# A one-core Perceiver layer: the state-space part's first chain placed in attention's batches 10 to 15, and a rewritten passage between its two halves

## The chip, the cores and the metric

The kernel runs on one core of one Trainium2 chip. The metric is the device time of one execution in microseconds (us), smaller is better. It is given as the median of the runs shown. Beside them one execution was taken by the hardware profiler, and all rows of this text are from it.

## The reference, cut to what matters

Three residual blocks follow each other on x of 16 x 64 x 512: a cross-attention over a context of 1601 rows per batch, a two-state recurrence with gates, and a small mixture of prototypes. The change touches the first two.

```python
x = x + xattn(layernorm(x), ctx)        # 16 heads of 32, keys and values from ctx; the mask-free mem part only
x = x + ssm(layernorm(x))
x = x + ffn(layernorm(x))

# ssm(x):
proj = x @ W_in.T                       # gate 1024, value_raw 1024, params 32 heads x 2
value = silu(dw_bias + causal_conv4(value_raw, dw_weight))
dt = clip(softplus(params[..., 0] + dt_bias), 1e-4, 0.1)
kd = 0.5 * sigmoid(params[..., 1])
bc = (value @ W_bc.T).reshape(B, T, H, 4, N);  bc = bc / (norm(bc) + 1e-8)   # Bz, Bx, Cz, Cx
# for each time step t, with A = exp(A_log):
S = 1 / (1 + dt*kd + dt*dt*A)
z = S * (z - dt*A*s + dt * Bz*u);  s = s + dt*z + dt * Bx*u
y = Cz.z + Cx.s
out = ((y + skip*value) * silu(gate)) @ W_out.T
```

(In the reference's attention the context serves as both of the concatenated parts, so each key stands twice and the softmax over one copy gives the same.)

## The kernel before, in words

Each engine has its own program, written in the order in which it is to run, and semaphores tie them together. Nothing is reordered at run time: an instruction that waits holds all that stand behind it on its engine.

**Attention** runs over 16 batches (`b`) of 13 key tiles each (`kt`, a "step"). In a step TensorE computes the scores of the next step in two parts (`s2`, L570), one or two score products that serve only the row maxima of the next batch (`s1`, L554), and the product of probabilities with values and with ones (`pv`, L583). ScalarE turns scores into exponentials (`probs`, L1041). VectorE reduces the maxima (`unit_max`, L1333), then `row_max` (L1337) and, after a transpose on TensorE (`turn_max`, L561), `shift` (L1342). Between these stand pieces of work for batch `b + 2`: keys and values (`kv`, L523; rounded on ScalarE, `k_lo` with L1315 and L1320 on VectorE), queries in groups (`q_products`, L507; `q_lo`, L1296 and L1303), and the turn of the values (`v_turn`, L533; `v_copy`). All three write PSUM bank 3, called `SIDE`, one after the other, and each use waits for the count `s_side` that says that the last one has been read. At a batch's end VectorE divides (`finish`, L1350 and L1352), and `attn_hi` and `attn_lo` split the result into two float16 halves. `constants(k)`, five pieces for k from 0 to 4 (L1366 and others), run on VectorE in batches 11 to 15 behind step 10's `shift`.

**The passage into the state-space part** comes after the last batch, as one chain: eight concat tiles (L649) with their residuals (L1439), moments (L1218), norm 2 for tokens 0 to 511 and norm 3 for the others (TensorE transposes L484, ScalarE high half L966, VectorE low half L1248), the parameters of both halves (L680, ScalarE L1077 to L1082, VectorE L1451 to L1479 on 64 partitions), eight value tiles (`wide`, L666) with a four-tap convolution (ScalarE `last_tap` L1102, VectorE L1520), silu (L1125) and the split into halves (L1127, L1508), the transposed dt (L718) and the spread coefficients (`spread`, L691, ScalarE L1090).

**The state-space part** runs over two halves of the batches (`hf`), each with 8 groups of 4 heads (`g`; `G` counts over both). In a group TensorE computes four products of the B and C rows (`bc(g, j)`, L743, 24 matmuls each), transposes values (L763), sums squares (`ss`, L753), and for the group before `kernels` (L782) and `outputs` (L803). ScalarE computes the norm (L1137 to L1141); VectorE scales it (`scaled`, L1549); the SP queue stores the rows and loads them back, spread over partitions (`norm_rows`), and VectorE multiplies (`vectors`, L1602 and L1605 to L1614). The recurrence itself (`recur`, L1495 and L1498) takes two VectorE instructions per time step; `chunk(g)` does 16 of its steps between `vectors(g)` and `scaled(g + 1)`. Units 0 and 1 of 32 steps each stand ahead of group 0. `masked` (L1556), `determinant` (L1589 to L1591) and `outputs` (L1565) follow.

**The passage between the halves**: eight gate tiles (L666) go through banks 0 to 3 with `kernels(7)` and the last `outputs` between them; VectorE gates (L1639) and splits (L1512); in the middle stands norm 6, which computes the second half's normalised input a second time (its first form, `early_h` and `early_l`, was overwritten by the recurrence); then come the out products (L872, 96 matmuls) and the second half's value tiles. The second half ends in the same gate order.

Weights come as float16 pairs in chunks `wh` and `wl`, two slots each, loaded by SP in the order `SEQ` when `chunk_used` says that the slot is free. POOL splits weights until about 420 us and is idle from there but for one memset.

## Time and profile before

| | |
|---|---|
| median of 3 runs | 1522.88 us (1519.73 to 1524.65) |
| the profiled execution | 1520.4 us |
| its span | 1518.7 us |
| TensorE busy | 1319.6 us, 87% |
| VectorE busy | 1015.0 us, 67% |
| ScalarE busy | 619.5 us, 41% |
| attention's last product ends | 620.3 us |
| first B and C product starts | 729.7 us |
| out products, first half | 1064.1 to 1086.7 us |
| out products, second half | from 1408.6 us |

The span runs from the first to the last instruction; the time of the execution has 1.7 us around it. Busy shares are means over stages with different limits. Rows of the timeline give the start in us, the duration in us, the engine, the line, the operation, what it writes and reads, and in brackets the idle time of the engine before it with what ended it. In the rows TensorE is PE, VectorE DVE, ScalarE ACT.

### The profile page before, as it was taken

The numbers are of one execution on the slowest core, as the hardware profiler recorded it, in microseconds if no ns is written. First come the engines' busy times: TensorE is split into PE (matmuls) and PEld (weight loads), VectorE is DVE, ScalarE is ACT, GpSimd is POOL, SyncE is SP. The second block draws the span as 40 slices with busy tenths as digits, with TensorE's granted clock in tenths as the row PEclk, the third lists the DMA queues.
The fourth block names the chain that finished last, engine by engine and source line by source line (L and its number), as shares of the span: only waits on it lengthen the run. The fifth ranks groups of instructions, "written<-read, shape, count | busy, mean of one in ns | idle before, by whom it ended". The sixth has DMA issues, their size and how long they took to land.

```text
span 1518.7 us, 27105 instructions
## 1 busy us (share of the span) xinstructions
PE 1319.6 (87%) x11458; PEld 618.6 (41%) x11458; DVE 1015.0 (67%) x1666; ACT 619.5 (41%) x1080; POOL 222.8 (15%) x166
## 2 busy tenths in 40 slices
PE   4799999999999998936759999975989999997778
PEld 3243344344444443312325554543434554553343
DVE  7766677777776776368668887776636778454642
ACT  5255555556555555364313323323334333322220
POOL 5575455454300000000000000000000000000000
PEclk8799999999999999967869998996999999998889
DMA  6868656555423200000213334330213433332101
GB/s 266 306 248 314 232 198 223 205 215 205 171 88 114 90 1 2 28 1 28 83 49 104 113 99 121 95 118 28 76 64 119 122 102 111 114 115 66 66 9 47
DMA packets 52056, 180.52 MB, mean 119 GB/s; under 512 B 6432, under 2 KB 6816, under 8 KB 49888
## 3 DMA queue, kind: packets, MB, share of 16 engines
q1 hardware_dynamic: 50928, 178.58, 34.0%
q8 instruction: 90, 1.47, 0.4%
q10 hardware_dynamic: 1008, 0.23, 0.1%
q14 instruction: 30, 0.25, 0.0%
HBM read 147.32 MB, written 31.46 MB: 118 GB/s over the span
## 4 chain that ended last, share of the span: by engine, by line
PE 68%; DVE 22%; ACT 4%; DMA 4%; issue 3%; SPq 0%; DVEq 0%; ACTq 0%
PE ps L743 17%; PE ps L583 12%; PE ps L523 6%; PE ps L570 6%; PE ps L554 6%; PE ps L782 3%; PE ps L666 3%; PE ps L872 3%; DMA arena<-norm_rows 2%; DVE arena L1495 2%; DVE arena L1498 2%; DVE arena L1303 1%; PE ps L936 1%; DVE arena L1333 1%; PE ps L649 1%
## 5 line engine op out<-in xcount | busy, mean ns | idle before, releaser
L1333 DVE TENSOR_REDUCE arena<-ps 128x1 f32<-128x802 f32 x256 | 248.4, 989 | 143.6 <-PE ps L554 142.2
L1041 ACT ACTIVATE arena<-ps 128x512 f32<-128x512 f32 (+1 forms) x416 | 228.5, 596 | 162.4 <-PE ps L570 160.5
L743 PE MATMUL ps<-arena,wh 128*128 128x512 f16 x1024 | 257.6, 410 | 10.5 <-ACT arena L1127 10.5
L743 PEld LDWEIGHTS ps<-arena,wh 128*128 128x128 f16 x1024 | 104.8, 104 | 146.6 <-issue 35.3
L570 PE MATMUL ps<-arena 104*128 104x512 f16 (+1 forms) x416 | 156.7, 388 | 0.3 <-ACT arena L1041 0.3
L554 PE MATMUL ps<-arena 96*128 96x401 f16 x512 | 133.2, 344 | 5.4 <-issue 2.9
L583 PE MATMUL ps<-arena 128*32 128x256 f32 (+1 forms) x1664 | 133.9, 393 | 3.9 <-DVE arena L1352 3.9
L583 PE MATMUL ps<-arena,ones 128*32 128x256 f32 (+1 forms) x1664 | 129.4, 383 | 0.0
L743 PE MATMUL ps<-arena,wl 128*128 128x512 f16 x512 | 120.9, 379 | 0.0
L463 POOL TENSOR_TENSOR wl<-wst,wh 128x1024 f16<-128x1024 f32 x50 | 107.0, 2140 | 4.2
L523 PE MATMUL ps<-arena 128*64 128x400 f32 (+1 forms) x512 | 104.1, 554 | 1.7 <-DVE arena L1315 1.6
L1153 ACT ACTIVATE arena<-ps 128x512 f32<-128x512 f32 x64 | 38.3, 598 | 145.7 <-PE ps L743 88.6
L1602 DVE TENSOR_TENSOR wst<-wst,arena 128x2048 f32<-128x2048 f32 x16 | 36.7, 2292 | 88.0 <-DMA arena<-norm_rows 88.0
L1495 DVE TENSOR_TENSOR arena<-arena 128x128 f32<-128x128 f32 x256 | 74.8, 292 | 18.6 <-ACT arena L1090 9.9
L782 PE MATMUL ps<-arena 32*64 32x64 f32 x2048 | 73.4, 307 | 15.7 <-issue 14.5
L1498 DVE TENSOR_TENSOR arena<-arena 128x128 f32<-128x128 f32 x256 | 74.8, 292 | 8.7
L782 PEld LDWEIGHTS ps<-arena 32*64 32x64 f32 x2048 | 67.3, 217 | 31.6 <-issue 27.5
L459 POOL TENSOR_SCALAR wh<-wst 128x1024 f16<-128x1024 f32 x50 | 53.3, 1065 | 179.1 <-DMA wst<-in_w 177.4
L743 PEld LDWEIGHTS ps<-arena,wl 128*128 128x128 f16 x512 | 50.1, 98 | 60.4
L666 PE MATMUL ps<-arena,wh 128*128 128x512 f16 x256 | 68.0, 414 | 5.0 <-ACT arena L1082 2.7
L570 PEld LDWEIGHTS ps<-arena 104*128 104x128 f16 (+1 forms) x416 | 41.0, 99 | 76.1 <-ACT arena L1041 49.3
L554 PEld LDWEIGHTS ps<-arena 96*128 96x128 f16 x512 | 45.2, 100 | 61.8 <-issue 31.2
(231 smaller groups left out, 1693.6 us busy)
## 6 DMA issues: line engine op xcount, KB each, us to landing
arena<-in_ctx SPq DMA_DIRECT2D x16, 3202.0 KB, 11.9
wst<-in_w SPq DMA_DIRECT2D x52, 512.0 KB, 7.2
wh<-w SPq DMA_DIRECT2D x46, 512.0 KB, 3.6
wl<-w SPq DMA_DIRECT2D x46, 512.0 KB, 4.5
arena<-norm_rows SPq DMA_DIRECT2D x64, 256.0 KB, 5.0
w<-wh SPq DMA_DIRECT2D x48, 256.0 KB, 4.8
w<-wl SPq DMA_DIRECT2D x48, 256.0 KB, 5.9
norm_rows<-arena SPq DMA_DIRECT2D x16, 256.0 KB, 2.0
```

The costliest lines, as they stand in the source:

```text
L463: nc.gpsimd.tensor_tensor(wl[:, d, lo], st, wh[:, d, lo], ALU.subtract).then_inc(s_wlo, 1)
L523: last = mm(ps[64 * r:64 * r + 64, kv_bank(b, p), 0:n], wkv[:, c, :], ctx[b % 2][:, c, k0:k0 + n], start=(c == 0), stop=(c == DC - 1))
L554: last = mm(ps[:, o + e, 0:KB], qs[0:96, b * 1024 + i * P:b * 1024 + (i + 1) * P], ks[b % 3][0:96, k0:k0 + KB], start=True, stop=True)
L570: mm(ps[0:nk, n % 2, :], ks[b % 3][0:104, kt * P:kt * P + nk], qs[0:104, b * 1024 + q * 512:b * 1024 + q * 512 + 512], start=True, stop=Tr ...
L583: last = mm(ps[32 * j:32 * j + 32, PVB, 256 * h:256 * h + 256].rearrange("p (c t) -> p c t", c=DC), a, pr[k % 2][0:nk, :].rearrange("p (c ...
L666: last = mm(dst, a[:, c, cols], b[:, c, :], start=(k == 0), stop=(k == 3 * DC - 1))
L743: last = mm(bank(j), a[:, c, j % 2, :], b[:, c, :], start=(k == 0), stop=(k == 3 * VC - 1))
L782: last = mm(ps[T * e:T * e + T, 6 + h % 2, col:col + T], one_batch(bt[32 * h:32 * h + 32, j, :], 2 * bp + e), one_batch(ct[32 * h:32 * h + ...
L1041: f(pr[k % 2][0:nk, 512 * q:512 * q + 512], ps[0:nk, n % 2, :], ACT.Exp, scale=SC).then_inc(s_exp, 1)
L1333: V.tensor_reduce(mxp[:, n // 2, n % 2:n % 2 + 1], ps[:, o:o + 2, 0:KB], AX.XY, ALU.max).then_inc(s_itemfree, 1)
L1495: V.tensor_tensor(rm.rearrange("p j (r s) -> p j r s", r=2), w[:, :, t, :].rearrange("p j (r s) -> p j r s", r=2), coef[:, :, k, :].unsque ...
L1498: V.tensor_tensor(w[:, :, t + 1, :], w[:, :, t, :], rm[:, ::-1, :], ALU.add).then_inc(s_rec, 1)
```

## The change

It puts the first half's chain into attention's written order, and it rewrites the two ends of the state-space halves.

- **Where the work goes.** Tables name a batch and a step for each piece: concat tiles 0 to 3 (`CAT_AT`), norm 2's transposes (`LN_AT`), parameters of half 0 (`PARAM_AT`, with twelve parts on VectorE, `PART_AT`), transposed dt (`DT_AT`), eight value tiles (`VAL_AT`), the spreads of units 0 and 1 (`SPREAD_AT`), 22 steps of the recurrence in batch 15 (`STEPS_AT`). Concat tiles 4 to 6 and one burst of all eight silu stand at step 8 of batch 15, the roundings in steps 9 to 12. Concat tile 7 follows `bc(0, 0)`, and norm 3 stands between the four products of group 0. The parameters of half 1 follow in groups 0 and 1 (`params(1, ...)`).
- **Banks.** Concat tiles 0 to 3, the norm's transposes, parameters and value tiles 0 to 3 use `SIDE` in turn with `kv` and `v_turn`; `side_free` waits for whichever use was before. The others use the banks 4 to 7 that the maxima leave free in batch 15.
- **Attention's own order.** `constants` moves to batches 5 to 9. From batch 10 on the second `kv` stands at step 6, not 5, and `k_lo` stands ahead of `row_max` in its step.
- **Roots.** The norms of tokens in the state-space part take `exp(-0.5 ln v)` per tile (`x1_scale`) in place of a square root and a reciprocal.
- **Memory.** The arena is laid out anew, so that the chain's tiles lie in context buffers and queries that are no longer used; `coef0` holds unit 0's coefficients inside the recurrence's plane.
- **Weight chunks.** Chunk 2 is loaded ahead of the last context; chunks 2 and 3 share slot 0; chunk 5 waits for the concat weights in slot 1, so for concat tile 7.
- **Passage.** Norm 3's two halves are stored to memory by POOL's queue (`x16`) and loaded back after the last gate tile; norm 6 is gone. Gates use six banks: tiles 4 and 5 come ahead of `kernels(7)`. `outputs(6)` stands ahead of `vectors(7)`, 8 of the 16 steps of `chunk(7)` ahead of `masked(7)` and 8 behind the gating, the last `outputs` behind gate tile 1 on VectorE.

The diff, cut to its core:

```diff
-KV_AT, Q_AT, V_AT, TURN_AT = (0, 5), 9, 12, 10
+Q_AT, V_AT, TURN_AT = 9, 12, 10
-CONST_AT = (11, 10)
+CONST_AT = (5, 10)
+CAT_AT = ((10, 4), (10, 10), (11, 4), (12, 4))
+CATBANK = (SIDE, SIDE, SIDE, SIDE, 5, 6, 7, 4)
+LN_AT = ((11, 10), (12, 10), (13, 4), (13, 10))
+VAL_AT = ((14, 2), (14, 5), (14, 8), (14, 11), (15, 2), (15, 3), (15, 4), (15, 5))
+VALBANK = (SIDE, SIDE, SIDE, SIDE, 4, 5, 6, 7)
+PARAM_AT, DT_AT, DAMP_AT = (14, 0), (14, 10), (14, 8)
+PART_AT = {3: (0, 1), 4: (2, 3), 5: (4, 5), 6: (6, 7), 7: (8,), 10: (9,), 11: (10, 11)}
+SPREAD_AT = {(14, 12): (0, 1), (15, 0): (2, 3), (15, 11): (4, 5), (15, 12): (6, 7)}
+SILU_AT, SCALE_AT = (15, 8), (15, 12)
+STEPS_AT = (0, 0, 2, 2, 2, 2, 2, 2, 2, 2, 2, 2, 2)
+LOW_AT, X1_AT = {10: (0, 1, 2), 11: (3, 4, 5), 12: (6, 7)}, {9: (4, 5), 10: (6,)}
+REST = 20
...
+        def kv_at(b):
+            return (0, 5) if b < 10 else (0, 6)
...
+        def side_free(eng, use):
+            if use_no[use] == 0:
+                return
+            prev = uses[use_no[use] - 1]
+            if prev[0] == "cat":
+                eng.wait_ge(s_x1, prev[1] + 1)
+            elif prev[0] == "ln":
+                eng.wait_ge(ln_sems[2][5], prev[1] + 1)
+            elif prev[0] == "val":
+                eng.wait_ge(s_cv, prev[1] + 1)
+            elif prev[0] == "param":
+                eng.wait_ge(s_pe1, 2)
+            else:
+                eng.wait_ge(s_side, side_count(use))
...
+            pool.wait_ge(ln_sems[3][4], 4)
+            pool.wait_ge(ln_sems[3][5], 4)
+            for k, half in enumerate((early_h, early_l)):
+                nc.gpsimd.dma_start(x16[k].rearrange("p (c t) -> p c t", c=DC), half).then_inc(s_xst, 16)
+            pool.wait_ge(s_xst, 32)
+            pool.wait_ge(s_gp, 8)
+            for k, half in enumerate((xbh, xbl)):
+                nc.gpsimd.dma_start(half, x16[k].rearrange("p (c t) -> p c t", c=DC)).then_inc(s_xld, 16)
...
+                    if (b, kt) in CAT_AT:
+                        cat(CAT_AT.index((b, kt)))
+                    if (b, kt) in LN_AT:
+                        ln_turn(LN_AT.index((b, kt)))
+                    if (b, kt) == PARAM_AT:
+                        params(0)
+                    if (b, kt) == DT_AT:
+                        dt_turn(0)
+                    if (b, kt) in VAL_AT:
+                        value_early(VAL_AT.index((b, kt)))
+                    for use in SPREAD_AT.get((b, kt), ()):
+                        spread(use // 4, use % 4)
+                    if (b, kt) == SILU_AT:
+                        for t in (4, 5, 6):
+                            cat(t)
...
+                    if hf == 0 and g == 0:
+                        bc(0, 0)
+                        cat(7)
+                        bc(0, 1)
+                        pe.wait_ge(s_bcc, 8)
+                        layer_norm(3, range(2))
+                        bc(0, 2)
+                        layer_norm(3, range(2, 4))
+                        bc(0, 3)
+                        values(0)
+                        ss(0)
+                        params(1)
+                        continue
...
-                    if v == 4:
-                        kernels(NG - 1)
-                    if v == 6:
-                        outputs(NG - 1)
-
                     if v < 4:
                         wait(pe, s_raw, 4 * NG * (hf + 1) - 3 + v)
+                    elif v == 4:
+                        pe.wait_ge(s_lg, NG * (hf + 1))
+                    elif v == 5:
+                        pe.wait_ge(s_yv, NG * hf + NG - 1)
                     else:
-                        wait(pe, s_gs, 8 * hf + v - 3)
-                    wide(hf, 2 + 2 * NG, v, bank(v % 4), s_gp)
-                if hf == 0:
-                    pe.wait_ge(s_kk, NG)
-                    layer_norm(6)
+                        pe.wait_ge(s_gs, 8 * hf + v - 5)
+                    wide(hf, 2 + 2 * NG, v, bank(v % 6), s_gp)
+                    if v == 5:
+                        kernels(NG - 1)
+                    if v == 7:
+                        pe.wait_ge(s_gs, 8 * hf + 6)
+                        outputs(NG - 1)
...
+                    if (b, kt) == SILU_AT:
+                        for v in range(VC):
+                            silu_early(v)
+                        nc.scalar.preload_act_table_set("natural_log_exp_and_others")
...
+            ln_late = halves_of(3, early_h, early_l)
+            ln_late[0](0)
+            ln_late[0](1)
+            advance(REST)
+            residual_1(7)
+            for i in range(2):
+                ln_late[1](i)
+                ln_late[0](i + 2)
+            advance(2 * TH - done[0])
+            for i in range(2, 4):
+                ln_late[1](i)
...
                 for g in range(NG):
+                    if g == NG - 1:
+                        outputs(g - 1)
                     vectors(g)
-                    chunk(g)
+                    if hf == 0 and g == 0:
+                        for part in range(9):
+                            params(1, part)
+                    if hf == 0 and g == 1:
+                        for part in range(9, 12):
+                            params(1, part)
+                        dve.wait_ge(s_grow, 2)
+                    if hf == 0 and g == 2:
+                        dve.wait_ge(s_dtc, 2)
+                    if g < NG - 1:
+                        chunk(g)
+                    else:
+                        chunk(g, 0, CHUNK // 2)
```

## Rows read from the trace of the kernel before

**Rows 1.** The page's part 4: shares of the chain that ended last.
```profile
PE 68%; DVE 22%; ACT 4%; DMA 4%; issue 3%; SPq 0%; DVEq 0%; ACTq 0%
```

**Rows 2.** Windows: stretch, length, busy us (instructions) per engine, clock, DMA share, GB/s.
```profile
506.00:538.00 32.00, 32.00 (x312) 13.02 (x310) 23.82 (x31) 18.55 (x35) 0.00 (x0) 1.00 0.00 1
570.30:598.50 28.20, 26.23 (x267) 10.24 (x263) 19.33 (x22) 14.31 (x27) 0.00 (x0) 0.94 0.00 1
598.50:620.30 21.80, 19.90 (x241) 7.69 (x234) 3.83 (x10) 13.60 (x26) 0.00 (x0) 1.00 0.01 2
620.30:729.70 109.40, 61.98 (x276) 28.84 (x273) 77.02 (x123) 51.66 (x58) 1.81 (x1) 0.77 0.08 29
```

**Rows 3.** The chain in order of time, concat and norm 2: start, us, what.
```profile
620.34 20.84 PE ps L649 x96
...
644.19 2.44 ACT arena L966
...
646.72 2.22 DVE arena L1248 x2
...
652.05 1.13 PE ps L484 x4
```

**Rows 4.** TensorE's wait for queries in batches 4 to 9, and the selection constants.
```profile
PE ps L533 <- DVE arena L1303: 5.8, 6, 1.6
...
L1366 DVE TENSOR_TENSOR sel_a<-ah,ident x2: 1211/1212/1214, 502.9 to 534.8; 32x1024 f16<-32x1024 f16 x2
```

**Rows 5.** Timeline of batch 12's steps 8 to 10, VectorE, then TensorE.
```profile
529.35 1.16 DVE L1315 SCALAR_TENSOR_TENSOR arena<-ps,arena 32x400 f16<-32x400 f32 x2
530.54 0.37 DVE L1320 COPY arena<-arena 32x800 f16<-32x800 f16 x1
530.93 1.94 DVE L1333 TENSOR_REDUCE arena<-ps 128x1 f32<-128x802 f32 x2
...
533.22 0.27 PE L561 MATMUL ps<-ident,arena 128*8 128x128 f32 x1
```

**Rows 6.** VectorE's timeline, parameters of both halves and one value tile's convolution.
```profile
683.52 0.42 DVE L1451 TENSOR_SCALAR arena<-arena 64x512 f32<-64x512 f32 x1 [5.54 <-ACT arena L1082]
...
684.43 4.99 DVE L1454 SCALAR_TENSOR_TENSOR arena<-arena 64x512 f32<-64x512 f32 x7
...
700.92 0.67 DVE L1479 SCALAR_TENSOR_TENSOR arena<-arena 32x512 f16<-32x512 f32 x1
...
716.55 2.27 DVE L1520 SCALAR_TENSOR_TENSOR wst<-ps,conv_w,wst 128x504 f32<-128x504 f32 x3 [0.20 <-ACT wst L1102]
```

**Rows 7.** ScalarE's timeline, the first silu of the value tiles.
```profile
705.86 1.28 ACT L1125 ACT_TABLE_LOAD   x1
707.15 0.72 ACT L1125 ACTIVATE arena<-wst,conv_b 128x512 f32<-128x512 f32 x1
```

**Rows 8.** Window of unit 0's 32 recurrence steps; chain from row scaling on; VectorE's next round.
```profile
729.76:750.66 20.90, 20.90 (x99) 9.45 (x100) 18.70 (x65) 4.17 (x8) 0.00 (x0) 0.91 0.14 51
...
784.09 2.01 DMA norm_rows<-arena
...
787.44 5.93 DMA arena<-norm_rows
793.39 2.30 DVE wst L1602
...
825.01 2.29 DVE L1602 TENSOR_TENSOR wst<-wst,arena 128x2048 f32<-128x2048 f32 x1 [5.66 <-DMA arena<-norm_rows]
```

**Rows 9.** Chain at both gate passages, and VectorE's timeline of two gate tiles.
```profile
1015.54 2.30 DVE wst L1602
...
1064.10 22.62 PE ps L872 x96
...
1408.55 17.67 PE ps L872 x72
...
1049.23 1.03 DVE L1639 TENSOR_TENSOR arena<-arena 128x512 f32<-128x512 f32 x1
...
1050.91 1.03 DVE L1639 TENSOR_TENSOR arena<-arena 128x512 f32<-128x512 f32 x1
```

693 lines of the change are left out of this document (433 added, 260 removed).

## The prediction, made blind

> **What bounds the kernel now.** I read the page first, for the chain that ended last: TensorE holds 68% of it and VectorE 22% [rows 1], so a change pays where TensorE waits. The windows by stage show where [rows 2]. In an attention batch (506 to 538) TensorE is busy all the time at full clock, VectorE 23.8 of 32 us, ScalarE 18.6. In batch 14 and 15 VectorE's load falls, to 3.8 of 21.8 us in the last. Between the last attention product and the first product of the B and C rows (620.3 to 729.7) TensorE is busy 62.0 of 109.4 us at a mean clock of 0.77: that is the serial passage concat, two norms, parameters, value convolution. Attention is thus full on TensorE until batch 13 and has holes on VectorE in the last two batches, and the passage is what can be filled into them. The other two places are the ways from the last norm-row product of each half to its out products, which the chain in order of time shows; their rows come with legs 4 and 5.
>
> **Leg 1, batches 5 to 13.** TensorE's added work adds in full, since it has no hole there. Four concat tiles at 20.84/8 = 2.6 us [rows 3] are 10.4; four sets of norm transposes at about 1.0 (1.13 with the last one's latency [rows 3]) are 4.0. More weighs that all of this goes through one PSUM bank, SIDE, in a written order, and TensorE stands still at the next user until the last one has been read. A norm tile is read by ScalarE for 2.44 us and then by VectorE for 2.42 (2.22 in the chain and 0.2 of overlap) [rows 3], 5.0 in all. TensorE has 2.75 us of other work until `v_turn` two steps later (a step of 1.9 and the score products of the next), so it waits 2.25, three times, and 2.6 once, where `kv` comes after a step with two maxima: 9.4. Three concat tiles at step 4 have 3.1 us until `kv` at step 6, while VectorE takes two maxima (0.97 each [rows 5]) and the residual of 0.7 to 4.0: 0.95 each, 2.9. `k_lo` stands now ahead of the row maximum in batches 10 to 13: 1.16 + 0.37 us [rows 5] before `row_max`, which today ends 0.15 us before TensorE wants it, so `turn_max`, and all behind it on TensorE, is 1.4 late, 5.6 in four batches. The selection constants move from batches 11 to 15, where nothing waits for them, to 5 to 9. There they stand between `shift` and `q_lo`, and TensorE's `v_turn` waits for `q_lo` already today, 5.8 us in six batches [rows 4]; a constant is 1.21 us [rows 4], with its small ones 1.3: five times, 6.5. Sum of leg 1: 10.4 + 4.0 + 9.4 + 2.9 + 5.6 + 6.5 = +38.8. Below it is bounded by TensorE's work alone, 14.4; above by the norm tiles' waits at their full 5.0 us, +50.
>
> **Leg 2, from 570.3 to the first norm-row product at 793.39 [rows 8], 223.1 us today.** I walked through the steps of batch 14 and 15 by each engine's written order.
> Batch 14 takes 28.2 us on TensorE today. It gets 2.6 (parameters), four value tiles of 2.6 and some 1.1 of small products, 14.1. But each value tile in SIDE waits until VectorE has convolved the one before. VectorE's parameter chain, today 683.52 to 701.6 for both halves, of which the last 2.4 are rows of half 1 and 1.4 a wait for ScalarE [rows 6], stands ahead of these convolutions. Step 4 ends on VectorE at 24.5 us (2.85 for `finish`'s end, maxima as TensorE gives them, 2.3 for parts 0 and 1, 2.9 for 2 and 3, 2.27 for the convolution [rows 6]), while TensorE is there at 20.1. The same happens at step 8 (37.7 against 33.2) and at step 11 (49.7 against 46.4). With these waits of 4.4, 4.5 and 3.3 us (each pushes back the steps behind it) the batch ends at 54.0, 25.8 later than today, near VectorE's own sum.
> Batch 15 is 19.0 us of TensorE today and gets four value tiles and three concat tiles (18.2) and spreads of 1.3; until step 8 TensorE leads and is there at 26.9. Then ScalarE is the bound: eight silu of 0.65 between two table loads of 1.28 [rows 7] end at 33.2, and the remaining four steps have two exponentials (1.1) and two roundings (1.2) each there, which with two spreads ends at 43.5. VectorE's low halves of the values follow: the first B and C product starts at 45.5 after batch 14's end. 22 steps of the recurrence, at 20.9/32 = 0.65 us [rows 8], hide in VectorE's holes of this batch.
> From there VectorE is the chain: its last two steps, `finish`, the rounding and two normalisations to +5.5, 20 steps 13.1, the last residual 2.0, two low halves and two normalisations 5.9, 22 steps 14.4, two low halves 4.8, determinant 2.1 and row scaling 0.7: +48.5. The DMA round of the norm rows is 793.39 - 784.09 = 9.3 [rows 8], so +57.8, against 63.7 today. TensorE waits in this time for the parameters of half 1 (ready at +45.7) but has its three other products behind it.
> Leg 2: 54.0 + 45.5 + 57.8 = 157.3, which is -65.8. The walk's bounds: the same with TensorE never waiting in batches 14 and 15 (40.7 + 42.8 + 57.8 = 141.3) and with VectorE's and ScalarE's work of these batches nowhere side by side (+12, 169).
> A rule speaks on the silu burst. The rows show a load of 1.28 us, and the silu starts at 707.15, when the load at 705.86 has just ended [rows 7]. The Trainium skill, ScalarE: Activation LUTs, What ACT_TABLE_LOAD costs, puts a switch at some 2.66 us, with a drain of about 1.38 on top of the load. By it the burst would be 2.8 us longer and the forecast 2.8 higher; this trace shows no drain, so I leave it out.
>
> **Leg 3, groups 0 and 1 of the first half.** The parameter chain of half 1 moves into VectorE's order behind `vectors(0)` and `vectors(1)`. There the ring is VectorE's own: norm-row product to norm-row product takes 825.01 - 793.39 = 31.6 us [rows 8], with VectorE's recurrence chunk ending just when the next scaling is issued. So nothing hides it: parts 0 to 8 are 10.2 us and, less the scheduling at the edge, +10.4; parts 9 to 11 are 3.8. +14.3, with bounds 0 (hidden under the DMA round, whose idle time is 5.7 us at 825.01, but comes later in the order) and 17, if TensorE, which `values(2)` holds until the late mask, is late as well.
>
> **Leg 4, the passage.** Today masking waits for 16 recurrence steps, the last outputs for that, and TensorE for a norm in the middle of the gating. After it 8 steps (5.2 us) come first, masking ends at +17.4 after the product at 1015.54 [rows 9], gates 4 and 5 are done before `kernels(7)`, gates 6 and 7 end at +20.8, the last outputs at +22.1, and gating runs at 1.68 us a tile (1050.91 - 1049.23 [rows 9]) so that tile 3 is split at +28.5. Today the out products start at 1064.10, +48.6 [rows 9]. That is -20.0. The 8 steps left, 5.2 us, lie on VectorE under the 20.8 us of out products. The norm of half 1 comes back over POOL's DMA queue; no row shows a transfer from it. The nearest ones take from 2.0 us to 5.9 [rows 8], the slack is 30 us, I take it as hidden; with a slack gone it would cost 6.
>
> **Leg 5, the end.** The same reordering without recurrence: today gates 4 and 5 run after `kernels(15)`, at half clock. With them ahead, the out products start when tile 3 is split, at 1399.9 instead of 1408.55 [rows 9]: -8.5, bounds -5 and -11.
>
> **Clock.** The windows show it at 0.94 in batch 14 where a single wait of 2 us fell, and at 1.00 in full batches [rows 2]. Some ten new waits of 2 to 4.5 us in leg 1 and 2 are estimated at +3, from 0 to +8.
>
> **Sum.** 38.8 - 65.8 + 14.3 - 20.0 - 8.5 + 3 = -38.2 us. The profiled execution took 1520.4 us (span 1518.7), the median of the runs is 1522.9, 2.5 above. So 1520.4 - 38.2 = 1482.2 in its terms, and **1485 us** for the median.
>
> **Rivals.**
> *No waits:* TensorE alone counts in legs 1 and 2 (14.4 - 81.8 instead of 38.8 - 65.8), -78.6, 1444 us; waits halved give 1465. For it: VectorE has 8 us free in every batch. Against: the bank's order, and that `v_turn` already waits. 0.17.
> *Half 1's parameters hide:* leg 3 is 0, 1471 us. For it: VectorE idles 5.7 us per round. Against: the order. 0.12.
> *The first chain moves without gain:* batches 10 to 15 grow by as much as the passage shrinks, so that legs 1 to 3 give 0 instead of -12.7, or up to +10; only legs 4 and 5 remain, 1494 to 1506 us. For it: three engines take turns through one bank 17 times. 0.17.
> *Slower:* the hand-over of SIDE costs everywhere its full round trip. Each of the 17 new uses (4 concat, 4 norm, 1 parameter, 4 values, and the four old uses behind the norms) would have to cost 2.3 us more than I count for the 38 us to be gone, from there it decides; at 3 us more each it gives 1536 us. For it, that a norm tile's round is 5.0 us; against it, that I count most of that round. 0.06.
> My forecast, 1475 to 1495: 0.48.
>
> **How the numbers follow.** 1485 is the likeliest case. 1462 to 1508 leaves out the full no-wait case (0.1) and the slower one with some of the third (0.1). A change of 0.3% (4.6 us) is about what a measurement of this kernel can tell from none. All but the last rival are faster by more: 0.92; the strip between, 0.02; slower 0.06.
>
> **What would show it.** Right: batches 10 to 13 longer by some 8 us each and 5 to 9 by 1.3, waits of TensorE for VectorE's low half of the norm and for the convolution; batch 14 near 54 us, and the first B and C product some 21 us earlier than at 729.7; first norm-row product near 766, the round to the next near 42 and 35.5, then 31.6 again; out products of half 0 at 28.5 instead of 48.6 us after the last norm-row product. Wrong: a batch 14 near 41 us (no waits), a first round of 31.6 (hidden), or norm tiles that hold TensorE 5 us each. It would also fail if ScalarE's silu burst delayed the attention by much more than counted, or if the queue of weight loads, which now waits in places for the last concat tile, were late for the third B and C product.

## The result, and the profile after

The changed kernel takes 1507.63 us (median of 4 runs, 1502.87 to 1509.8) against 1521.31 before (1519.68 to 1524.65): ratio 0.991, interval 0.988 to 0.994, 13.7 us less where 38 were forecast. The profiled execution took 1509.8 us (span 1508.0, before 1518.7), so in profile terms the gain is 10.7 us. The page's chain still belongs to TensorE, with less of it than in [rows 1]:

```profile
PE 57%; DVE 26%; DMA 7%; ACT 3%; issue 3%; POOL 2%; SPq 1%; DVEq 0%; POOLq 0%; ACTq 0%
```

To see where the forecast and the kernel part, I cut both spans at the same instructions: VectorE's reciprocal at each batch's end and the norm-row product of each group. The columns of windows are as in [rows 2]. Before, batches 4 to 9 and batch 14:

```profile
227.10:441.80 214.70, 207.89 (x1945) 86.81 (x1944) 155.30 (x205) 120.27 (x235) 89.21 (x63) 0.98 0.53 196
...
570.90:598.90 28.00, 26.03 (x262) 10.12 (x261) 18.75 (x23) 14.45 (x27) 0.00 (x0) 0.94 0.00 1
```

After, batches 4 to 9, batches 10 to 13 one by one, and batch 14:

```profile
227.20:460.30 233.10, 215.74 (x1944) 89.21 (x1943) 162.80 (x220) 120.44 (x234) 93.14 (x64) 0.94 0.49 180
...
460.30:501.90 41.60, 39.17 (x340) 15.91 (x337) 26.16 (x39) 19.13 (x38) 0.00 (x0) 0.97 0.27 105
501.90:542.20 40.30, 35.58 (x328) 14.74 (x327) 27.42 (x37) 21.50 (x40) 0.00 (x0) 0.99 0.21 83
542.20:584.50 42.30, 37.58 (x329) 15.18 (x327) 27.50 (x37) 21.30 (x38) 0.00 (x0) 0.94 0.01 1
584.50:629.80 45.30, 38.99 (x321) 15.55 (x321) 28.37 (x36) 23.15 (x37) 0.00 (x0) 0.88 0.00 1
...
629.80:690.00 60.20, 47.93 (x341) 18.59 (x340) 37.71 (x59) 22.00 (x40) 0.00 (x0) 0.85 0.01 3
```

The two numbers to read in each row are the length and TensorE's busy time; their difference is what TensorE waited. In batches 4 to 9 TensorE has the same products as before (1944 and 1945) and is busy 7.8 us more for them, at a granted clock of 0.94 instead of 0.98. The lower level (1.2 GHz) fell on more of them.

The norm-row products, which correspond to [rows 8] and [rows 9]; the first, second and third of half 0, its last, and the first and last of half 1:

```profile
793.93 2.29 DVE L1901 TENSOR_TENSOR wst<-wst,arena 128x2048 f32<-128x2048 f32 x1 [11.73 <-DMA arena<-norm_rows]
...
835.69 2.29 DVE L1901 TENSOR_TENSOR wst<-wst,arena 128x2048 f32<-128x2048 f32 x1 [5.59 <-DMA arena<-norm_rows]
...
871.72 2.29 DVE L1901 TENSOR_TENSOR wst<-wst,arena 128x2048 f32<-128x2048 f32 x1 [5.98 <-DMA arena<-norm_rows]
...
1028.75 2.29 DVE L1901 TENSOR_TENSOR wst<-wst,arena 128x2048 f32<-128x2048 f32 x1 [2.70 <-DMA arena<-norm_rows]
...
1149.29 2.29 DVE L1901 TENSOR_TENSOR wst<-wst,arena 128x2048 f32<-128x2048 f32 x1 [8.65 <-DMA arena<-norm_rows]
...
1366.74 2.29 DVE L1901 TENSOR_TENSOR wst<-wst,arena 128x2048 f32<-128x2048 f32 x1 [1.58 <-DMA arena<-norm_rows]
```

The kernel before, first and last of half 1:

```profile
1153.73 2.29 DVE L1602 TENSOR_TENSOR wst<-wst,arena 128x2048 f32<-128x2048 f32 x1 [8.67 <-DMA arena<-norm_rows]
...
1371.29 2.29 DVE L1602 TENSOR_TENSOR wst<-wst,arena 128x2048 f32<-128x2048 f32 x1 [4.37 <-DMA arena<-norm_rows]
```

The first product stands at 793.93, where it stood before (793.39), and not at 766: the whole first half's chain moved into attention gained nothing up to there. All of the net gain comes behind 1028.75. Stage by stage, in us, the forecast's terms beside what the two traces show:

| stage | forecast | measured |
|---|---|---|
| batches 0 to 3 | 0 | +0.1 |
| batches 4 to 9 | +6.5 | 233.1 - 214.7 = +18.4 |
| batches 10 to 13 | +32.3 | 169.5 - 129.1 = +40.4 |
| batch 14 | +25.8 | 60.2 - 28.0 = +32.2 |
| batch 14's end to the first product | 103.3 long | 103.9 long |
| round 1, round 2 | 42.0, 35.5 | 41.8, 36.0 |
| rounds 3 to 7 of half 0 | 0 | 157.0 - 158.8 = -1.8 |
| last product of half 0 to first of half 1 | -20.0 | 120.5 - 138.2 = -17.7 |
| half 1's rounds | 0 | -0.1 |
| last product to the end | -8.5 | 141.3 - 147.4 = -6.2 |
| clock, on its own | +3 | in the stages above |

Nearly all of the 27 us that are missing lie in batches 4 to 14. TensorE's busy time splits them. Batches 4 to 9 have 7.8 us more with no work added. Batches 10 to 13 have 151.3, where the 129.1 of before and the 14.4 added make 143.5: 7.8 again. Batch 14 has 47.9, where 26.0 and 14.1 make 40.1: 7.8 a third time. That is 23.4 us of lower clock against +3 in the forecast. That the three parts are equal is chance: the same products, counted in the other kernels below that leave a stage as it is, give 6.5 to 10.6, 5.5 to 7.8 and 6.6 to 7.9 us. The waits, in contrast, are 17.4 in batches 4 to 9 (6.8 before, 6.5 more forecast), 18.2 in 10 to 13 (17.9 forecast) and 12.3 in 14 (13.9 forecast). These are TensorE's waits in batches 5 to 9, then in 10 to 13, then for the value tiles of batch 14 (us in total, times, longest):

```profile
PE ps L615 <- DVE arena L1519: 14.9, 5, 3.7
```
```profile
PE ps L643 <- DVE arena L1553: 6.1, 4, 1.5
PE ps L652 <- ACT arena L1180: 4.3, 4, 1.2
PE ps L615 <- DVE arena L1636: 3.3, 3, 1.1
PE ps L605 <- DVE x L1618: 2.7, 3, 0.9
PE ps L605 <- DVE arena L1636: 1.7, 1, 1.7
```
```profile
PE ps L707 <- DVE arena L1722: 10.1, 3, 4.2
```

L615 is `v_turn`, L643 `turn_max`, L605 `kv`, L652 the score products, L707 a value tile. Only the first is far from its forecast: 9.9 above the 5.0 that the same five batches waited before, where 6.5 were counted. VectorE's rows of batch 6 show why, and POOL's beside them:

```profile
334.71 1.22 DVE L1582 TENSOR_TENSOR sel_a<-ah,ident 32x1024 f16<-32x1024 f16 x1
335.85 1.25 DVE L1512 COPY arena<-arena 32x1024 f16<-32x1024 f16 x1
337.12 1.72 DVE L1519 SCALAR_TENSOR_TENSOR arena<-ps,arena 32x256 f16<-32x256 f32 x4
```
```profile
335.70 1.13 POOL L533 TENSOR_SCALAR wh<-wst 128x1024 f16<-128x1024 f32 x1 [20.16 <-DMA wst<-in_w]
```

The constant takes its 1.22 us as counted. But the query copy behind it, which took 0.42 us at 329.33 in the kernel before, now starts 0.15 us after POOL's rounding of a weight piece and takes 1.25. POOL's instruction ends at 336.83 and the copy 0.27 us later, so the copy stood still for most of its time. The Trainium skill, SBUF — State Buffer, Who interferes with whom, says that VectorE's copies can take a port pair that it shares with GpSimd (POOL), and that whoever issues first has it for its whole instruction; the trace agrees, at +0.8 us a copy. In four of the five batches the copy meets a POOL instruction and takes 1.15 to 1.25 us, and in all four it ends 0.27 or 0.28 us behind POOL's end; before, it did so in one of them. One of the two casts of batch 8 took 1.44 instead of 0.68. The copy met POOL in batch 4 as well (1.03 us), where no constant stands; that gives 0.6 of the 10.6 us by which this stage's waits grew, and has nothing to do with the constants.

What the lower clock costs is seen on groups of the same size. The value tiles in batch 14 are 12 products each; this is the chain in order of time:

```profile
643.97 2.69 PE ps L707 x12
...
656.91 4.45 PE ps L707 x12
...
670.77 4.45 PE ps L707 x12
...
684.03 4.45 PE ps L707 x12
```

The first comes with no long wait ahead and takes 2.69 us; the three that waited for VectorE's taps take 4.45. Three waits, 10.1 us together, thus cost 5.3 more right behind them. The forecast had the length of these waits and priced what follows them at next to nothing.

### The profile page after: what moved, and what is told of

The parts are those of the page before. It is cut to its first block, busy times and chain, and to the rows that moved or that the text cites. A ratio compares the mean times of both kernels' runs of the same rounds, so it can differ in the third digit from the quotient of the medians.

```text
span 1508.0 us, 27137 instructions
## 1 busy us (share of the span) xinstructions
PE 1334.9 (89%) x11458; PEld 621.7 (41%) x11458; DVE 1014.1 (67%) x1679; ACT 609.6 (40%) x1092; POOL 227.3 (15%) x170
## 4 chain that ended last, share of the span: by engine, by line
PE 57%; DVE 26%; DMA 7%; ACT 3%; issue 3%; POOL 2%; SPq 1%; DVEq 0%; POOLq 0%; ACTq 0%
PE ps L665 12%; PE ps L864 9%; PE ps L605 6%; PE ps L707 5%; PE ps L652 5%; PE ps L636 5%; DMA arena<-norm_rows 4%; DVE arena L1702 3%; DVE arena L1699 3%; PE ps L1011 3%; PE ps L906 2%; DVE arena L1549 1%; PE ps L1075 1%; DMA norm_rows<-arena 1%; PE ps L684 1%
## 5 line engine op out<-in xcount | busy, mean ns | idle before, releaser
L652 PE MATMUL ps<-arena 104*128 104x512 f16 (+1 forms) x416 | 160.3, 396 | 6.2 <-ACT arena L1180 6.0
L605 PE MATMUL ps<-arena 128*64 128x400 f32 (+1 forms) x512 | 110.3, 581 | 8.3 <-DVE x L1618 2.7
L1351 ACT ACTIVATE arena<-ps 128x512 f32<-128x512 f32 x64 | 38.2, 598 | 144.0 <-PE ps L864 89.2
L707 PE MATMUL ps<-arena,wh 128*128 128x512 f16 x256 | 67.4, 411 | 11.5 <-DVE arena L1722 10.1
L652 PEld LDWEIGHTS ps<-arena 104*128 104x128 f16 (+1 forms) x416 | 41.6, 100 | 84.3 <-ACT arena L1180 51.8
L906 PEld LDWEIGHTS ps<-arena 32*64 32x64 f32 x2048 | 67.0, 217 | 19.9 <-issue 15.6
L1170 ACT ACTIVATE arena<-ps 32x401 f16<-32x401 f32 (+1 forms) x64 | 31.9, 498 | 97.7 <-PE ps L605 96.9
```

The costliest lines, as they stand in the source:

```text
L605: last = mm(ps[64 * r:64 * r + 64, kv_bank(b, p), 0:n], wkv[:, c, :], ctx[b % 2][:, c, k0:k0 + n], start=(c == 0), stop=(c == DC - 1))
L652: mm(ps[0:nk, n % 2, :], ks[b % 3][0:104, kt * P:kt * P + nk], qs[0:104, b * 1024 + q * 512:b * 1024 + q * 512 + 512], start=True, stop=Tr ...
L707: last = mm(dst, a[:, c, cols], b[:, c, :], start=(k == 0), stop=(k == 3 * DC - 1))
L906: last = mm(ps[T * e:T * e + T, 6 + h % 2, col:col + T], one_batch(bt[32 * h:32 * h + 32, j, :], 2 * bp + e), one_batch(ct[32 * h:32 * h + ...
```

## The experiments

Each kernel was timed in three rounds. Where only a stage is at stake, its length in the profiled execution decides and not the whole kernel: in the changed kernel and the six below that leave batches 4 to 9 as they are, these batches took 230.4 to 236.3 us. Batches 10 to 13 together took 167.2 to 169.5 us where their waits were left alone, batch 12 of them 42.0 to 42.4 and batch 13 43.0 to 45.3, and batch 14 took 59.9 to 61.3. Whole kernels scatter by 4 us and more around their median.

**The constants alone**, in the kernel before:
```diff
-CONST_AT = (11, 10)
+CONST_AT = (5, 10)
```


> The kernel before with one part of the change alone: the five selection constants in batches 5 to 9, step 10. The prediction's theory (a constant delays the query low half and so the value turn by its own 1.3 us, nothing more) expects +6.5 us, about 1528 us. The rival theory (the longer wait also lowers TensorE's clock for some microseconds, and shifts the query copy onto POOL's weight split) expects what batches 4 to 9 of the changed kernel show, +14 to +19 us, about 1538 us, with value-turn waits of 2.3 us and more and a granted clock of 0.92 to 0.96 in these batches.

1541.11 us, ratio 1.0115 (1.007 to 1.016). Batches 4 to 9 take 233.4 us, the 233.1 of the changed kernel. So all of its growth there is this one line, moved from batches in which nothing waited for it, and it costs 19 us by itself.

**The constants in key tile 5**, in the changed kernel:
```diff
-CONST_AT = (5, 10)
+CONST_AT = (5, 5)
```


> The changed kernel with the constants at step 5 of the same batches, where VectorE idles 3.4 us behind the second key product. The prediction's theory expects -6.5 us against the changed kernel (about 1501 us), the clock theory -14 to -18 us (about 1491 us), with batches 5 to 9 back at 35 to 36.5 us each.

1498.32 us, ratio 0.984 (0.980 to 0.988); batches 4 to 9 took 226.1 us. Of the 18.4 us 7.0 are gone. TensorE is still busy 5.5 us more than before (213.4 against 207.9). Its wait for the queries is back near the old 5.0 us, but a new one has come, as VectorE's maxima there are late for the score products:

```profile
PE ps L615 <- DVE arena L1519: 5.4, 5, 1.7
PE ps L636 <- DVE arena L1549: 4.9, 5, 1.1
```

**The constants where VectorE is idle**: behind the first maximum of key tile 0.
```diff
                             unit_max(b + 1, i)
+                            if kt == 0 and i == EARLY and 0 <= b - CONST_AT[0] < 5:
+                                constants(b - CONST_AT[0])
...
-                    if 0 <= b - CONST_AT[0] < 5 and kt == CONST_AT[1]:
-                        constants(b - CONST_AT[0])
```


> The changed kernel, in which each selection constant of batches 5 to 9 stands on VectorE behind the first maximum of key tile 0, where VectorE idles 3.9 us in every batch, instead of between shift and q_lo in key tile 10. Same batches, same work, same POOL beside it. Theory A (the 18 us that batches 4 to 9 grew are all one thing, the wait of TensorE for q_lo and the clock that this wait takes): the wait is as in the kernel before (0.8 us a batch), the clock as well (0.97), batches 5 to 9 together 180 us instead of 196.0, the kernel 15 to 16 us shorter, near 1492. Rival B (VectorE has no free place, any 1.3 us more is felt behind it as in key tile 5): 9 shorter, near 1498. Rival C (the forecast: only 1.3 us per constant and no clock): 6.5 shorter, near 1501.

1492.5 us, ratio 0.982 (0.978 to 0.985). Batches 4 to 9:

```profile
225.20:440.60 215.40, 208.28 (x1947) 86.89 (x1944) 170.37 (x220) 120.51 (x235) 92.30 (x65) 0.98 0.53 195
```

Length and TensorE's busy time are those of before (214.7 and 207.9), though VectorE does more. The constant itself meets POOL there and takes 2.71 us where it took 1.22, and that costs nothing:

```profile
300.38 2.71 DVE L1582 TENSOR_TENSOR sel_a<-ah,ident 32x1024 f16<-32x1024 f16 x1
303.59 0.99 DVE L1549 TENSOR_REDUCE arena<-ps 128x1 f32<-128x802 f32 x1 [0.50 <-PE ps L636]
```

**The row maximum ahead of `k_lo`** in VectorE's order, in the changed kernel:
```diff
+                        if kt == TURN_AT - 1:
+                            row_max(b + 1)
                         for p in range(2):
                             if b + 2 < B and kt == kv_at(b)[p] + 3:
                                 k_lo(b + 2, p)
                         if kt == TURN_AT - 1:
-                            row_max(b + 1)
                             shift(b + 1)
```


> The changed kernel with the row maximum ahead of the key low half in step 9 of batches 10 to 13 and the shift behind it. By waits alone (6.1 us of TensorE for the maximum in four batches) -6 us, about 1502 us; if each wait also costs clock, -8 to -12 us; if other waits on the side bank take its place (concat tile 1 and the value turn come next), -2 us or less.

1507.79 us, ratio 0.990: no change. The wait of `turn_max` (6.1 us) is gone, and `k_lo`, later by as much, now holds the norm's and the concat's transposes and products at the shared bank, 3.6 us. TensorE's waits in batches 10 to 13 fall from 18.2 to 15.7 us, but their length, 167.4, is within the 167.2 to 169.5 of kernels that leave them alone, so no gain is shown. The term was right; it could not be had back by a swap.

**TensorE's wait filled with useless products**, ahead of `v_turn` in batches 5 to 9 (each stands in the last key tile of the batch before the one it computes for):
```diff
-                mm(ps[0:nk, n % 2, :], ...).then_inc(s_s2, 1)
+                for _ in range(9 if kt == 0 and q == 1 and 6 <= b <= 10 else 1):
+                    last = mm(ps[0:nk, n % 2, :], ...)
+                last.then_inc(s_s2, 1)
```


> The changed kernel with more work for TensorE: in batches 5 to 9 the last score product ahead of the value turn is computed nine times instead of once, 8 x 0.22 = 1.8 us of useless matmuls in each of five waits of 2.3 to 3.7 us. If only the waits cost, the time stays as it is (+0 to +1 us). If the clock that falls after the wait costs as well, it gets shorter, by up to 7 us, with the granted clock of batches 5 to 9 near 1.00.

1501.14 us, ratio 0.987, which looks like a success and is none. Its stage is as long as before the filling, and its clock is the same 0.94:

```profile
225.50:458.70 233.20, 224.33 (x1985) 92.47 (x1984) 163.39 (x219) 121.00 (x235) 94.17 (x65) 0.94 0.49 180
```

TensorE waits 8.5 us less and is busy 8.6 us more, and the 40 repeats are 8.8. Nothing like the 7.8 us of clock came back; waits of 0.6 to 2.3 us were left, and `kv` behind them again took longer than its 2.91. The 6.5 us of the whole kernel lie in stages that it does not touch, within the scatter.

**The same ahead of the value tiles** (11 repeats each ahead of tiles 1 to 3) **and of `turn_max`** (5 each, which stand in batches 11 to 13 and not in 10 to 12 as the expectation says), by the dictionary `{(11, 11): 6, (12, 11): 6, (13, 11): 6, (14, 6): 12, (14, 9): 12, (14, 12): 12}` in place of the condition above:

> The changed kernel, in which TensorE repeats the last score product (the same operands, the same bank, nothing else changed) 11 more times ahead of the second, third and fourth value tile of batch 14 and 5 more times ahead of the maxima's transpose in batches 10 to 12: useless work of some 0.22 us each at full clock, 7.3 us in batch 14 and 1.1 us in each of the three batches, all in front of a wait that is 3 to 4 us long in batch 14 and 1.5 us in the others. Theory A (TensorE's idle stretch lowers the clock granted to the work behind it): value tiles 1 to 3, at 4.45 us each now, come near 2.7, and batch 14 is 3 to 5 us shorter though TensorE does more; batches 10 to 12 each 0.5 to 1 shorter; in all 4 to 8, near 1501. Rival B (the clock is low there for another reason, or the added work outlasts the wait): value tiles stay near 4.4 and batch 14 is as long or up to 3 longer, 1507 to 1511.

1499.77 us, ratio 0.987. Batch 14:

```profile
629.80:686.80 57.00, 51.78 (x374) 21.26 (x375) 37.76 (x60) 22.29 (x40) 0.00 (x0) 0.90 0.01 3
```

3.2 us shorter with 33 useless products (some 7.2 us) in it. TensorE's own work went from 47.9 to 44.6 us. The three tiles tell it one by one, with what was left of the wait in brackets:

```profile
657.01 2.92 PE L709 MATMUL ps<-arena,wh 128*128 128x512 f16 x8 [1.87 <-DVE arena L1724]
...
670.87 1.90 PE L709 MATMUL ps<-arena,wh 128*128 128x512 f16 x8 [1.13 <-DVE arena L1724]
...
682.45 1.90 PE L709 MATMUL ps<-arena,wh 128*128 128x512 f16 x8
```

Where 1.87 us were left, the tile still ran at the lower level. Where 1.13 or nothing was left, it ran at the upper one. Batches 11 to 13 did not move (40.3, 42.4, 45.2): filling two thirds of `turn_max`'s 1.5 us, down to 0.45, changes nothing. In the next experiment these waits stand as they were (6.1 us), and the clock of batches 11 to 13 is 1.00 all the same, so they cost their own length alone.

**The same ahead of the waits behind the norm tiles**, `{(12, 0): 6, (13, 0): 6, (13, 7): 6, (14, 0): 6}`:

> The changed kernel, in which the last score product is repeated 5 more times (1.1 us at full clock) ahead of the waits that follow the norm tiles: at v_turn in batches 11, 12 and 13 (1.1 us of wait each, behind one of 1.2 us for ScalarE), and at the kv products of batch 13 (1.7 us). Behind them kv takes 3.7 to 4.6 us in the changed kernel where it takes 2.91 at full clock. Theory A (also in batches 10 to 13 the clock that TensorE loses, 7.8 us of its busy time, comes from its own waits): kv behind the filled waits comes near 2.9, batches 12 to 14 are together 2 to 5 us shorter. Rival B (waits of 1 to 2 us are too short for a filling to help, since the repeats also put off the exponential that reads their bank): unchanged or up to 2 longer, kv still at 3.7 to 4.6.

1502.59 us, ratio 0.989 (0.986 to 0.993). Batches 12 and 13:

```profile
541.40:581.70 40.30, 36.64 (x334) 15.26 (x333) 27.41 (x37) 21.27 (x39) 0.00 (x0) 1.00 0.01 1
581.70:621.70 40.00, 35.85 (x333) 14.96 (x330) 28.31 (x37) 23.29 (x38) 0.00 (x0) 1.00 0.00 1
```

The clock is 1.00 where it was 0.94 and 0.88. The two batches are 7.3 us shorter, and TensorE is busy 4.1 us less although it does 15 more products; against the shortest untouched 12 and 13 of any run it is still 4.7 us. This kernel and the two below that have this filling all show 40.3 and 40.0 us for them, and none of the others less than 42.0 and 43.0. `kv` behind the norm tiles, 4.60 us in the changed kernel, is back at its full-clock time:

```profile
605.70 4.60 PE L605 MATMUL ps<-arena 128*64 128x400 f32 x16 [1.73 <-DVE arena L1636]
```
```profile
600.07 2.91 PE L605 MATMUL ps<-arena 128*64 128x400 f32 x16 [0.65 <-DVE arena L1638]
```

Batch 14 took 1.0 us more (61.2), which leaves open whether clock won here is lost again there.

**All fillings at once** (the three sets of repeats above, the first again in batches 5 to 9 and not in 4 to 8 as the expectation says, those ahead of `turn_max` left out):

> The changed kernel with the repeated score products of all three earlier fillings at once: 8 more ahead of v_turn in batches 4 to 8, 5 more ahead of the waits behind the norm tiles, 11 more ahead of value tiles 1 to 3. Some 23 us of useless products and no wait's cause removed. Theory A (the clock lost behind waits is most of what the forecast missed, and the stages add): 6.5 + 7.2 + 3.4 = 17 us shorter than the changed kernel in the profiled spans, near 1491, kv at 2.91 and value tiles near 2.7. Rival (what the clock gives back in one stage is lost in the next): less than 10 shorter, above 1498.

1496.26 us, ratio 0.984 (0.982 to 0.986), span 1492.5, which is 15.5 less than the changed kernel. Three stages in order, batches 4 to 9, 10 to 13, 14:

```profile
225.00:457.70 232.70, 224.59 (x1985) 92.53 (x1984) 162.45 (x219) 121.18 (x235) 93.90 (x65) 0.94 0.49 181
457.70:620.00 162.30, 148.41 (x1333) 61.44 (x1332) 109.26 (x145) 85.26 (x153) 0.00 (x0) 0.99 0.12 48
620.00:676.30 56.30, 49.65 (x374) 20.63 (x372) 37.57 (x61) 22.25 (x40) 0.00 (x0) 0.94 0.02 3
```

In 10 to 14 they add up: 7.2 + 3.9 = 11.1 us against the changed kernel (at least 4.9 + 3.7 = 8.6 against the shortest kernels without them). Nothing is lost again, and without its 20 repeats (4.4 us) TensorE's work in 10 to 13 is 144.0 us, near the 143.5 counted above. In 4 to 9 again nothing comes back (0.4 us), so that 11.5 of the 17 expected are there; the other 4 us of the 15.5 lie in stages without an edit.

**Value taps ahead of the parameter parts**, in VectorE's order of batch 14:
```diff
-                    if b == PARAM_AT[0]:
-                        for part in PART_AT.get(kt, ()):
-                            params(0, part)
                     for v, (vb, vk) in enumerate(VAL_AT):
                         if 13 * b + kt == 13 * vb + vk + 2:
                             conv_early(v)
+                    if b == PARAM_AT[0]:
+                        for part in PART_AT.get(kt, ()):
+                            params(0, part)
```


> The changed kernel, in which VectorE does the three taps of value tile v (conv_early) ahead of the parameter parts of the same key tile instead of behind them, in key tiles 4, 7 and 10 of batch 14. Parameter parts of 2.8, 2.2 and 1.3 us (6.3 in all) no longer stand between a value tile's last tap and the buffer that TensorE's next value tile waits for (10.1 us of such waits now, and the 12 products behind each take 4.45 us instead of 2.69). Theory A (these waits are on the path, and each also costs granted clock afterwards): batch 14 becomes 8 to 11 us shorter than its 60.3, 6.3 by the waits and the rest by value tiles back near 2.7 us, the kernel near 1498. Rival B (waits on the path, clock not tied to them): 6.3 shorter, value tiles still at 4.45. Rival C (the parameter chain, later by up to 2.2 us at each of its places, sets the first spreads): batch 14 shorter, but given back before the first B/C product, within 1 us of 1507.6.

1502.97 us, ratio 0.989. Batch 14 is 54.9 us, 5.3 shorter and not 8 to 11: the value tiles' waits fall from 10.1 to 5.0, but the parameter parts now stand ahead of VectorE's maxima, for which the score products wait:

```profile
PE ps L707 <- DVE arena L1722: 5.0, 3, 2.6
PE ps L636 <- DVE arena L1549: 3.1, 2, 2.3
```

TensorE's busy time falls from 47.9 to 43.4 with the same products. Of the 5.3 us gained 4.5 are clock, which fits theory A, and 0.8 are wait; theory A's size of 8 to 11 us is not reached.

**Half 1's parameters in the wait for the norm rows**: parts 0 to 8 behind `determinant(1)`.
```diff
                     if hf == 0 and g == 0:
-                        for part in range(9):
-                            params(1, part)
+                        dve.wait_ge(s_pe1, 4)
...
                     if g + 1 < NG:
                         determinant(g + 1)
+                    if hf == 0 and g == 0:
+                        for part in range(9):
+                            params(1, part)
```


> The changed kernel, in which VectorE does parts 0 to 8 of half 1's parameters behind determinant(1), where it waits for the norm rows, instead of between the first norm-row product and the recurrence's first 16 steps; parts 9 to 11 stay. The 10.4 us of work are the same. Forecast's view (all of VectorE's work in round 0 to 1 is on the path but for the wait for the norm rows, which is 5.7 us long): the first round becomes 5.7 us shorter than its 41.8, the second stays at 36.0, the kernel near 1502. Rival (the wait's end depends on the recurrence's steps or on masked(0), which now come 10.4 us sooner and bring the norm rows sooner too): the wait moves with them, and nothing is saved, 1507.6.

1503.03 us, ratio 0.989. The first round is 36.2 us instead of 41.8: 5.6 less, where 5.7 were expected.

**The gates' old order**, with the stored norm kept (banks `v % 4`, `kernels(7)` ahead of gate tile 4, `outputs(7)` ahead of tile 6, VectorE's whole chunk ahead of `masked(7)`, `outputs(7)` ahead of gating), in both halves:
```diff
-                    wide(hf, 2 + 2 * NG, v, bank(v % 6), s_gp)
-                    if v == 5:
-                        kernels(NG - 1)
...
+                    wide(hf, 2 + 2 * NG, v, bank(v % 4), s_gp)
...
-                    if g < NG - 1:
-                        chunk(g)
-                    else:
-                        chunk(g, 0, CHUNK // 2)
+                    chunk(g)
```


> The changed kernel with the gates' order of the kernel before in both halves (banks v%4, kernels(7) ahead of gate tile 4, outputs(7) ahead of tile 6, the whole chunk ahead of masked(7), outputs(7) on VectorE ahead of gating), with the stored norm kept. It splits the passage's -17.7 us and the end's -6.2 us. Theory A (the two parts add up; in the passage the gates' order is worth what it is at the end, the stored norm the rest): passage +6.2 and end +6.2, together +12.4, near 1520; the stored norm alone is then -11.5. Rival B (without the norm in the middle the old order costs the passage nothing, since VectorE's gating set it): end +6.2 only, near 1514. Rival C (the forecast's 8.5 in each): +17, near 1524.

1522.2 us, ratio 1.002 (1.000 to 1.004): level with the kernel before. The passage is 128.9 us instead of 120.5, the end 147.8 instead of 141.3. The gates' order is worth 8.4 and 6.5 us, the stored norm 9.3 (138.2 - 128.9). The last norm-row product of half 0 stands at 1021.45 us in this kernel, at 1028.75 in the changed one and at 1015.54 before [rows 9]: with the constants moved and half 1's parameters in the first two rounds, the first half's chain in attention loses 6 to 13 us up to there, and the stored norm gives back 9.3.

**The moves together**: constants behind the first maximum of key tile 0, taps first, parameters in the wait, and 6 repeats ahead of value tiles 1 to 3; then without the repeats; then with 5 repeats behind the norm tiles and 4 ahead of value tiles 1 and 2.

> The changed kernel with four edits together: the constants behind the first maximum of key tile 0, value taps ahead of the parameter parts, parts 0 to 8 of half 1's parameters behind determinant(1), and the last score product repeated 6 more times ahead of the second, third and fourth value tile of batch 14. Theory A (they lie in different stages and add up): 16 (constants), 4.7 and 4.6 (the two moves, as measured alone) and 1 to 2 of the repeats, together 26 to 27, near 1481. Rival B (the constants give only 9): near 1488. Rival C (the stages are not independent, a stall that ends in one opens in the next): above 1491.

1483.96 us, ratio 0.976 (0.973 to 0.980).

> The combined kernel without the repeated score products: constants behind the first maximum of key tile 0, value taps ahead of the parameter parts, parts 0 to 8 of half 1's parameters behind determinant(1). Tells what the repeats gave there. Theory A (once the value tiles' waits are down to 5 us in three, there is little for a filling to give): batch 14 at 55, the kernel the same as with them within 0.2%, 1481 to 1487. Rival (they give what they gave alone, 3.4 us in batch 14): 1487 to 1489.

1480.8 us, ratio 0.975 (0.972 to 0.978): batch 14 is 54.5 us against 55.1 with the repeats. The waits for the taps are down to 3.4 us in three here, the longest 1.4, and the filling gives nothing.

> The kernel with the three moves (constants behind the first maximum of key tile 0, value taps first, half 1's parameters in the wait) and the fillings that still have a wait to fill: 5 more products behind each norm tile's place as before, 4 more ahead of value tiles 1 and 2. Theory A (the norm tiles' clock loss is independent of the moves): batches 12 and 13 at 40, 5 to 6 us shorter than the three moves alone, near 1475. Rival (lost again in batch 14 or later): within 2 us of the three moves' 1480.8.

1466.9 us (1466.57 to 1471.26), ratio 0.964 (0.962 to 0.966), the fastest of all. Batches 4 to 9, 10 to 13 and 14:

```profile
226.40:441.30 214.90, 208.31 (x1945) 86.90 (x1944) 168.37 (x219) 120.51 (x235) 93.44 (x65) 0.98 0.53 195
441.30:603.60 162.30, 148.40 (x1334) 61.40 (x1332) 109.30 (x145) 85.31 (x153) 0.00 (x0) 0.99 0.12 48
603.60:659.10 55.50, 44.53 (x348) 17.76 (x346) 37.52 (x60) 22.02 (x40) 0.00 (x0) 0.94 0.01 3
```

In the profiled spans it is 8.8 us below the three moves alone, of which batches 10 to 13 are 5.7 (162.3 against 168.0).

## Why the prediction was wrong

**The step that failed is the clock**, "some ten new waits of 2 to 4.5 us ... estimated at +3, from 0 to +8". It measures 23.4 us, 20.4 more than forecast, and that is most of the 27 missing. The runs show the cause for two of its three parts, batches 10 to 13 and batch 14: with the waits of batches 11 to 14 filled, and no cause of a wait changed, the clock of batches 11 to 13 goes to 1.00, that of 14 to 0.94, and 11.1 us come back. For batches 4 to 9 the filling fails, but the same clock comes back when the constants are moved away (208.3 us of TensorE's time, as before). So the constants' place is shown to be the cause there; that it works through the length of the wait is not shown. How I came to the small number: I read one row of the kernel before, batch 14 with a clock of 0.94 [rows 2], as the price of one wait of 2 us, which is 1.7 us of 28, and then did not multiply it by the waits I had listed. Had I done so, twelve waits of 2 us and more (five for the queries, four norm tiles, three value tiles) would have made some 20. The estimate failed at arithmetic that its own row allowed.

**The constants' term** was +6.5 and is 10.6 of waits, before the clock (0.6 of them in batch 4, by the copy that met POOL without any constant). The 1.2 us each were right. Nearly all of the missing part is what the constant pushes: the query copy slid under POOL's weight rounding, where it takes 1.25 instead of 0.42 us. I named what was queued behind the constant on VectorE, and not what ran beside it in the later place.

**Leg 1's other waits** stand: 18.2 measured, 17.9 forecast, with `turn_max` 6.1 for 5.6 and the concat 2.7 for 2.9. The norm tiles' 9.4 came as 9.3, though half of them at another place than given: ScalarE's reading of the norm tile holds the next exponential, and TensorE waits for that at the score products (4.3 us).

**Leg 2** has the walk right and the clock missing. Batch 14's waits are 12.3 us for 13.9; from its end to the first product 103.9 for 103.3. The first B and C product is 45.1 us behind batch 14's end (735.10), 45.5 forecast, but it stands 5.4 us later than before and not 21 earlier, since all that came ahead of it was late. The trace shows no drain on ScalarE's table switch here either: the exponentials end at 715.38, the load starts at 715.40 and takes 1.28 us, and the silu start at 716.70.

**Leg 3** holds, 41.8 and 36.0 for 42.0 and 35.5, and the experiment of 5.6 us shows the rest of its reading, that the wait for the norm rows was free to be used. The rival by which it would hide as written is out.

**Leg 4** is -17.7 instead of -20.0. The out products start 29.7 us behind the last norm-row product (28.5 forecast), since the last gates end at 22.1 instead of 20.8, and they take 23.52 us instead of 22.62:

```profile
1044.33 6.51 PE ps L707 x24
...
1058.44 23.52 PE ps L1011 x96
```

The norm that comes back over POOL's queue stayed hidden, as forecast: the first value tile of half 1 starts at 1081.8, as soon as the out products are through.

**Leg 5** is -6.2 for -8.5; the out products start 29.7 us behind the last norm-row product (1396.4), 7.6 sooner than before and 1.1 later than forecast [rows 9]. The other 1.4 us are lost behind their start.

**The rivals.** "The first chain moves without gain" (0.17) comes nearest, though it was still too mild: up to the first norm-row product 0.5 us are lost and up to the last of half 0 13.2, where it has 0 to 10 for legs 1 to 3, and its 1494 to 1506 us end just below the measured 1507.6. But the reason is another: not three engines taking turns through one bank (that was counted, and right), but mostly the clock behind the waits that this makes. "No waits" is out. For "slower" the 17 uses would have had to cost 2.3 us more each; they cost about 15.6 / 17 = 0.9 more (the clock's parts in batches 10 to 13 and 14), so this one is out.

## What to carry to other kernels

A stall of TensorE can be paid twice: as long as it lasts, and again in the products behind it, part of which run at the lower clock. In this kernel waits of about 2 us and more mostly were, and the 1.5 us ahead of `turn_max` were not. Read the price of one such wait from rows of the trace (busy time of the same products with and without) and multiply it by every wait of that kind that the change adds. When an instruction is inserted ahead of a wait, look at what runs beside the instructions that it pushes, and put it where its engine idles: five constants of 1.2 us cost 18 us in one place and less than 1 us in another. And compare stages cut at the same instructions; a median of the whole kernel that moves by 6 us can be something the edit has not touched.

## What the runs showed of the hardware

Useless products can shorten a kernel: 20 more in batches 11 to 13 made them 7.3 us shorter, and the granted clock of the three was 1.00 (upper level, 2.4 GHz) instead of 0.99, 0.94 and 0.88. It helped at waits that they nearly closed and not at others: a value tile with 1.87 us of wait left in front took 4.45 us, one with 1.13 took 2.76. Yet in batches 5 to 9 waits of about 1.1 us left still ended in a slow `kv`, and in the kernel before waits of the same 0.83 us were followed by a `kv` of 2.91 us in some batches and of 4.59 in others:

```profile
368.00 0.99 PE L533 MATMUL ps<-ident,arena 32*128 32x32 f32 x13 [0.83 <-DVE arena L1303]
370.81 2.91 PE L523 MATMUL ps<-arena 128*64 128x401 f32 x16
...
402.82 0.99 PE L533 MATMUL ps<-ident,arena 32*128 32x32 f32 x13 [0.83 <-DVE arena L1303]
405.63 4.59 PE L523 MATMUL ps<-arena 128*64 128x401 f32 x16
```

So the length of the last wait alone does not tell whether the clock falls. What else does is left open here. The Trainium skill, TensorE: Matmul & The Clock Gate, A second HAM failure mode: psum-queue depth-cycling, describes short idles between groups of products that make the clock swing between its two levels; the slow `kv` of these rows agrees, with 1.7 us for one such swing.
